# A decoder layer on eight cores: the rotation of K against V moved to the V side and to GpSimd, with another order of calls

### Which function is being tuned?

```python
# per batch row: x is 128 tokens x 512
Xn = layernorm(layernorm(x)) * gamma + beta
Q, K, V = split(Xn @ W_in + b_in, 3)
K, V = rotary(K), rotary(V)                    # first 256 of 512 columns
A = sum over tokens of (K / |K|) * (V / |V|)
A = 0.5 * A + 0.5
x = x + (A * Q) @ W_out + b_out + X            # X: the normed input
x = x + attention(layernorm(x), ctx, ctx)      # 32 query heads, 8 key-value heads
x = x + ffn(layernorm(x))                      # top 2 of 8 adapters, 2048 hidden
```

### What does the change do?

GpSimd turns V by the double angle, with a swap of neighbouring columns, as soon as V is kept. VectorE multiplies K with V and K with the turned V; the folds are gone. The sum over tokens reads two operands in place of three, and the table of shares has 7 columns in place of 11. The double-angle tables are made in the same place of `rope`, with the cosine-sine product doubled. All lists of calls stand in another order.

```diff
+                tab.step(pool.tensor_tensor(sin, ffn_scratch[:, 0:ROT], ffn_scratch[:, ROT:2 * ROT], ALU.subtract))
+                tab.link(pool.tensor_tensor(cos, cos, cos, ALU.add))
+            def turn_v(g, b):
+                pool.wait_ge(v_kept.sem, v_kept.count(g, b + 1))
+                v, by_cos = KV[g][:, b, 1, 0:ROT], turned_v[:, b, :]
+                by_sin = KV[g][:, b, 0, 0:ROT]
+                if g:
+                    pool.wait_ge(kv_used.sem, kv_used.count(0, b + 1))
+                tab.step(pool.tensor_tensor(by_cos, v, sin, ALU.mult))
+                for o in range(2):
+                    tab.step(pool.tensor_tensor(by_sin[:, o::2], v[:, 1 - o::2], cos[:, o::2], ALU.mult))
+                tab.wait()
+                pool.tensor_tensor(by_cos, by_cos, by_sin, ALU.add).then_inc(v_turned.sem, 1)
...
             def multiply_kv(g, b):
                 dve.wait_ge(norms.sem, norms.count(g, 2 * (b + 1)))
+                dve.wait_ge(v_turned.sem, v_turned.count(g, b + 1))
                 k, v = KV_B[g][b][0], KV[g][:, b, 1, :]
                 l1.link(dve.tensor_tensor(KV[g][:, b, 0, :], k[:, :], v[:, :], ALU.mult))
-                for o in range(2):
-                    last = dve.tensor_tensor(v[:, o:ROT:2], k[:, 1 - o:ROT:2], v[:, o:ROT:2], ALU.mult)
-                last.then_inc(kv_used.sem, 1)
-            def fold_kv(g, b):
-                by_cos, by_sin = KV[g][:, b, 1, ROT:2 * ROT], KV[g][:, b, 1, 0:ROT]
-                dve.tensor_tensor(by_cos, KV[g][:, b, 0, 0:ROT], sin, ALU.mult)
-                dve.tensor_tensor(by_sin, by_sin, cos, ALU.mult).then_inc(pr_rdy.sem, 1)
+                dve.tensor_tensor(v[:, 0:ROT], k[:, 0:ROT], turned_v[:, b, :], ALU.mult).then_inc(kv_used.sem, 1)
...
             def sum_tokens(g, b):
-                even_odd = [(prod[:, 0, 0:ROT], 1, 1), (prod[:, 1, ROT:2 * ROT], 3, 5), (prod[:, 1, 0:ROT], 7, 9)]
+                even_odd = [(prod[:, 0, 0:ROT], 1, 1), (prod[:, 1, 0:ROT], 3, 5)]
```

The order of TensorE's calls around the first sum:

```diff
             project_q(0, 0)
+            turn_xn(1, 1)
+            project_q(0, 2)
             project_q(0, 1)
-            project_q(0, 2)
+            project_kv(1, 0, 0)
+            project_q(0, 3)
             sum_tokens(0, 0)
-            project_q(0, 3)
-            project_kv(1, 0, 0)
             project_kv(1, 0, 1)
```

More of the change, by code:

```diff
@@ L462, in _ @@
             load_x(0)
+            load_columns()
             load_piece(0)
-            load_columns()
             load_piece(1)
             load_piece(2)
-            load_piece(4)
             load_x(1)
+            load_rope()
             load_piece(3)
             load_bkv()
+            load_piece(4)
+            load_piece(6)
             load_piece(5)
-            load_piece(6)
             load_piece(7)
-            load_rope()
             load_piece(8)
+            load_bout()
             load_bq()
+            load_piece(9)
+            load_keys()
+            load_piece(11)
+            load_rows()
+            load_values()
             load_piece(10)
-            load_bout()
             load_piece(12)
-            load_piece(11)
-            load_keys()
-            load_piece(9)
             load_piece(13)
-            load_values()
+            load_piece(15)
             load_piece(14)
-            load_rows()
-            load_piece(15)
             load_piece(16)
             load_piece(17)
+            load_piece(20)
             load_piece(18)
-            load_piece(20)
             load_piece(19)
@@ L580, in low_weighted @@
                 pool.tensor_tensor(t2s[:, s, 1, :], T2[:, s, :], t2s[:, s, 0, :], ALU.subtract).then_inc(t2_lo.sem, 1)
+            query_padding()
+            value_padding()
+            norm_scales(0)
+            double_angles()
+            norm_scales(1)
             keys_ones()
[L584 to L587, removed]
             token_weights(0, 0)
-            value_padding()
+            turn_v(0, 0)
+            turn_v(0, 1)
             token_weights(0, 1)
-            token_weights(1, 0)
+            turn_v(1, 0)
             query_norm(0, 0)
             query_norm(0, 1)
+            token_weights(1, 0)
+            turn_v(1, 1)
             token_weights(1, 1)
@@ L828, in _ @@
             exps(0, 1, 5)
+            keep_values(0, 2)
             exps(0, 1, 6)
             exps(0, 1, 7)
+            make_base(1, 0)
+            make_base(1, 1)
             keep_values(0, 3)
@@ L847, in _ @@
             gelu2(0, 3)
-            high_sum(0, 2)
             gelu1(0, 4)
             high_weighted(0, 2)
+            high_sum(0, 2)
             high_weighted(0, 3)
-            gelu1(0, 5)
             high_sum(0, 3)
             gelu2(0, 4)
-            high_weights(18)
+            gelu1(0, 5)
             gelu2(0, 5)
             gelu1(0, 6)
-            high_sum(0, 4)
             gelu1(0, 7)
-            gelu2(0, 6)
             high_weighted(0, 4)
             high_weighted(0, 5)
+            gelu2(0, 6)
+            high_sum(0, 4)
             gelu2(0, 7)
-            high_weights(19)
             high_sum(0, 5)
+            high_weights(18)
+            second_queries(1, 0, 1)
+            load_gelu()
+            gelu1(0, 8)
             high_weighted(0, 6)
[L867 to L870, removed]
             gelu1(0, 9)
             high_weighted(0, 7)
+            high_sum(0, 6)
             second_queries(1, 1, 0)
             high_sum(0, 7)
+            gelu2(0, 8)
             gelu2(0, 9)
+            high_weighted(0, 8)
             gelu1(0, 10)
+            high_weighted(0, 9)
             gelu1(0, 11)
-            high_weighted(0, 8)
-            high_weighted(0, 9)
             high_sum(0, 8)
@@ L887, in _ @@
             high_weighted(0, 11)
+            high_sum(0, 10)
+            high_sum(0, 11)
             gelu2(0, 12)
-            high_sum(0, 10)
             gelu1(0, 13)
-            high_sum(0, 11)
+            high_weights(19)
             gelu2(0, 13)
+            high_sum(0, 12)
+            gelu1(0, 14)
             second_queries(1, 1, 1)
-            gelu1(0, 14)
-            high_sum(0, 12)
             gelu1(0, 15)
+            high_sum(0, 13)
+            high_weighted(0, 12)
             gelu2(0, 14)
-            high_weighted(0, 12)
             gelu2(0, 15)
-            high_weighted(0, 13)
             exps(1, 0, 0)
             exps(1, 0, 1)
+            high_weighted(0, 13)
             exps(1, 0, 2)
             exps(1, 0, 3)
-            high_sum(0, 13)
-            high_weighted(0, 14)
+            high_sum(0, 14)
+            high_sum(0, 15)
             exps(1, 0, 4)
             exps(1, 0, 5)
-            high_sum(0, 14)
+            high_weighted(0, 14)
             exps(1, 0, 6)
-            high_sum(0, 15)
             exps(1, 0, 7)
             high_weighted(0, 15)
+            high_weights(20)
             exps(1, 1, 0)
@@ L936, in _ @@
             gelu2(1, 3)
-            high_sum(1, 2)
             gelu1(1, 4)
-            gelu1(1, 5)
             high_weighted(1, 2)
             high_weighted(1, 3)
+            high_sum(1, 2)
             gelu2(1, 4)
+            high_sum(1, 3)
+            gelu1(1, 5)
             gelu2(1, 5)
-            high_sum(1, 3)
+            high_sum(1, 4)
+            high_weighted(1, 4)
             gelu1(1, 6)
-            high_sum(1, 4)
-            load_gelu()
             gelu1(1, 7)
-            high_weighted(1, 4)
+            gelu2(1, 6)
+            high_sum(1, 5)
             high_weighted(1, 5)
-            gelu2(1, 6)
+            high_weighted(1, 6)
+            gelu1(1, 8)
             gelu2(1, 7)
-            high_sum(1, 5)
             high_sum(1, 6)
-            high_weighted(1, 6)
+            high_sum(1, 7)
+            gelu2(1, 8)
+            gelu1(1, 9)
+            gelu1(1, 10)
             high_weighted(1, 7)
[L957 to L960, removed]
+            high_weighted(1, 8)
+            high_sum(1, 8)
             gelu2(1, 9)
-            gelu1(1, 10)
-            high_weighted(1, 8)
+            gelu2(1, 10)
+            high_sum(1, 9)
             gelu1(1, 11)
-            high_sum(1, 8)
-            high_sum(1, 9)
             high_weighted(1, 9)
-            gelu2(1, 10)
-            high_sum(1, 10)
-            gelu2(1, 11)
             high_weighted(1, 10)
             gelu1(1, 12)
+            gelu2(1, 11)
+            gelu1(1, 13)
             high_weighted(1, 11)
-            gelu1(1, 13)
+            high_sum(1, 10)
+            high_sum(1, 11)
             gelu2(1, 12)
@@ L977, in _ @@
             gelu1(1, 14)
-            high_sum(1, 11)
+            gelu1(1, 15)
+            high_weighted(1, 12)
+            high_weighted(1, 13)
+            gelu2(1, 14)
             high_sum(1, 12)
             high_sum(1, 13)
[L981 to L984, removed]
             gelu2(1, 15)
-            high_sum(1, 14)
             high_weighted(1, 14)
             high_weighted(1, 15)
+            high_sum(1, 14)
             high_sum(1, 15)
@@ L1422, in _ @@
```

(216 more changed lines are left out.)

199 lines of the change are left out of this document (88 added, 111 removed).

### What does the profiler show before the change?

The page is one execution under the profiler, slowest core; times in us unless marked ns, Lnnn a source line. Parts: engine busy times, 40 slices in busy tenths (PEclk is TensorE's granted clock), DMA queues, the critical chain, the costliest instruction groups (busy, mean ns, idle before and its releaser), DMA issues.

```text
span 243.9 us, 5131 instructions; the slowest of 8 cores (237.9 to 243.9 us)
## 1 busy us (share of the span) xinstructions
PE 226.0 (93%) x1961; PEld 153.6 (63%) x1961; DVE 169.7 (70%) x388; ACT 133.2 (55%) x278; POOL 52.2 (21%) x95
## 2 busy tenths in 40 slices
PE   6789999999998787499999999999999999999994
PEld 6634674566765432368889895444557868867651
DVE  3677757679765999676898889677796546445253
ACT  2395895259416876062988777743012765555320
POOL 6508910211000010200323324311100222222230
PEclk9999999999857999959999999999999999999999
DMA  6997004990089100540810000000002000000002
GB/s 144 280 320 209 0 7 106 186 251 0 3 192 315 55 0 0 194 154 0 276 70 4 0 3 3 1 0 3 0 3 86 0 3 1 3 0 4 0 0 86
DMA packets 10703, 18.06 MB, mean 74 GB/s; under 512 B 4020, under 2 KB 5044, under 8 KB 10040
## 3 DMA queue, kind: packets, MB, share of 16 engines
q1 hardware_dynamic: 10680, 17.75, 26.0%
HBM read 16.70 MB, written 1.05 MB: 73 GB/s over the span
## 4 chain that ended last, share of the span: by engine, by line
PE 74%; DVE 15%; POOL 3%; DMA 2%; ACT 2%; issue 2%; DVEq 0%; ACTq 0%; POOLq 0%
PE bank L1763 18%; PE bank L1806 16%; PE bank L1585 4%; PE bank L1783 3%; PE bank L1567 3%; PE bank L1650 3%; PE bank L1695 3%; DVE Qp L1102 3%; PE bank L1768 3%; PE bank L1769 3%; PE bank L1711 3%; DVE w L1013 3%; PE bank L1603 3%; DVE stat L1018 2%; DMA X<-in_x 2%; PE bank L1675 2%
## 5 line engine op out<-in xcount | busy, mean ns | idle before, releaser
L1763 PE MATMUL bank<-xnT_then_h3T,w 128*128 128x256 f16 x384 | 49.0, 282 | 0.0
L1806 PE MATMUL bank<-w_in_and_w_out_then_w,hs 128*128 128x512 f16 x192 | 45.8, 379 | 0.0
L580 POOL TENSOR_TENSOR ffn_scratch<-ffn_scratch 128x256 f16<-128x256 f32 x32 | 25.4, 805 | 88.0 <-ACT ffn_scratch L756 88.0
L1763 PEld LDWEIGHTS bank<-xnT_then_h3T,w 128*128 128x128 f16 x384 | 38.2, 101 | 5.8
L749 ACT ACTIVATE OUT<-bank,cols 128x256 f32<-128x256 f32 x64 | 28.6, 469 | 23.0 <-PE bank L1769 17.8
L1806 PEld LDWEIGHTS bank<-w_in_and_w_out_then_w,hs 128*128 128x128 f16 x192 | 18.0, 98 | 18.4 <-issue 1.6
L1205 DVE TENSOR_TENSOR ffn_scratch<-OUT,rhoB 128x256 f32<-128x256 f32 x32 | 14.7, 458 | 20.8 <-ACT OUT L749 13.2
L1102 DVE TENSOR_REDUCE Qp<-bank 128x4 f32<-128x512 f32 x32 | 20.0, 684 | 0.3 <-PE bank L1675 0.3
L1219 DVE TENSOR_TENSOR hs<-ffn_scratch,hs 128x256 f16<-128x256 f32 x32 | 13.9, 433 | 8.0 <-ACT hs L760 7.8
L1013 DVE SCALAR_TENSOR_TENSOR w_in_and_w_out_then_w<-region_b,w_in_and_w_out_then_w 128x1024 f16<-128x1024 f32 (+2 forms) x13 | 16.4, 1281 | 1.4 <-ACT w_in_and_w_out_then_w L643 1.3
L1768 PE MATMUL bank<-zT,lb1h 128*128 128x256 f16 x64 | 16.3, 273 | 0.0
(11 more groups left out here) (227 smaller groups left out, 446.5 us busy)
## 6 DMA issues: line engine op xcount, KB each, us to landing
region_b<-in_w2t SPq DMA_DIRECT2D x4, 1024.0 KB, 7.7
hs<-in_w1t SPq DMA_DIRECT2D x3, 1024.0 KB, 6.7
X<-in_x SPq DMA_DIRECT2D x2, 512.0 KB, 8.5
hs<-in_w_in SPq DMA_DIRECT2D x2, 512.0 KB, 7.3
region_b<-in_w_in SPq DMA_DIRECT2D x2, 512.0 KB, 11.2
region_b<-in_w_out SPq DMA_DIRECT2D x2, 512.0 KB, 13.5
region_b<-in_b1t SPq DMA_DIRECT2D x2, 512.0 KB, 7.2
region_b<-in_w1t SPq DMA_DIRECT2D x1, 1024.0 KB, 9.8
```

The costliest lines, as they stand in the source:

```text
L580: pool.tensor_tensor(t2s[:, s, 1, :], T2[:, s, :], t2s[:, s, 0, :], ALU.subtract).then_inc(t2_lo.sem, 1)
L1763: mm(HB[g][c][:, 0:T], w1[:, wp, k, cs], h3T[:, xp, k, :], start=(k == 0 and (xp, wp) == PASSES[0]), stop=False, skip_group_check=True)
L1806: mm(bank[:, :], hs[:, xp, c, b * S:(b + 1) * S], w2[:, wp, c, :], start=(c == 0 and (xp, wp) == PASSES[0]), stop=False, skip_group_check= ...
```

### How long did it take before?

| | before |
|---|---|
| median of 3 runs | 245.77 us (244.28 to 247.76) |
| the profiled execution | 245.81 us |
| its span, on the slowest core | 243.9 us |
| TensorE busy | 226.0 us, 93% of the span |
| VectorE busy | 169.7 us, 70% |
| ScalarE busy | 133.2 us, 55% |
| GpSimd busy | 52.2 us, 21% |
| TensorE's share of the chain that ended last | 74% |
| VectorE's share of it | 15% |

### What did the forecast say?

The prediction took TensorE to bound the kernel, busy for 93% of the span, with VectorE the limit only from 80 to 100 us. It summed 245.8 - 2.0 (TensorE) - 0.8 (VectorE) = 243.0 us, range 239.0 to 247.5 us.

### What happened to the run time?

New time over old: 0.9874, so faster.

| | before | after |
|---|---|---|
| median of 9 runs each | 245.39 us | 241.98 us |
| ratio | | 0.9874, 95% interval 0.9835 to 0.9913 |
| the profiled execution | 245.81 us | 240.53 us |
| its span, slowest core | 243.9 us | 238.7 us |
| TensorE busy in it | 226.0 us | 220.9 us |

A forecast was written before the change was run, and what follows sets the result against it.

The forecast's parts named there:

- TensorE drops 2.0 us, and nearly all lie on the path: Token sums: two of six groups dropped, four fewer matmuls saving 0.5 us each sum, 2.0 us in all, nearly whole.
- the clock of 0.74 in that stretch: TensorE's mean clock from 60 to 80 us before; a repeat in gaps of the new order would cost 3 us.
- VectorE saves 3.7 us, of which 0.8 count: Products and folds: 0.9 us saved per batch row, 3.7 us for four; perhaps 0.8 us count before 100 us.
- the limit from 80 to 100 us: Only in this stretch was VectorE taken as the limit: 18.95 of 20 us busy, TensorE 15.49.
- The turn just fits in front of the first sum: First row: turn from about 29 to 32.3 us on GpSimd, with 2.6 us of other matmuls ahead of the sum.
- The new order counts as nothing on average: Reordered lists of calls in the whole kernel: no gain or loss counted in the forecast time.
- The prediction's strongest rival: Late first-row product delays queries and output projection 3 us, clock gaps cost 3 more: 251 us; slower by over 2%: 0.06.

### Why was the prediction right, and where it was wrong?

The gain has two causes, both shown. The first is work taken from TensorE: each of the four sums over the tokens lost four of its twelve two-column float32 matmuls, in stretches in which TensorE has hardly any idle time. With these matmuls put back into the changed kernel, and nothing else, the time rose from 241.9 to 243.8 us and the mean over the cores from 237.5 to 240.1 us; the whole change had brought that mean down from 240.8 us, so this is most of the gain in the mean. The second is the new order of calls: alone, with the old arithmetic, it brought the time from 245.9 to 243.6 us, though the mean by 0.6 us only, and without it the new arithmetic gained nothing. Why it helps the slowest core more than the mean is shown only in part.

The forecast of 243.0 us was 1.0 us above the 241.98 us measured. That it came so near is in part luck: of the 4.1 us between 245.9 and 241.9 us, 2.3 came with the new order, forecast as nothing, and 1.8 with the arithmetic, forecast as 2.8.

- **TensorE drops 2.0 us, and nearly all lie on the path.** Right. Each sum's two-column part fell from 1.47 to 1.00 us, so 0.47 us for each sum and 1.9 us in all. With the same time filled by other matmuls the mean over the cores rose by 1.7 us.
- **Left out of the sum: the clock.** In the kernel before, six of eight cores fell to 1.2 GHz somewhere between 62 and 76 us, after at least 6 us in which TensorE had been almost fully busy; in the changed kernel two cores fell in the answering stretch, and five of the others later, for 3 to 4 us at a time. The mean granted clock rose from 0.974 to 0.986. With the narrow matmuls put back it was six again, and the mean granted clock went from 0.9855 to 0.9785; with wide float16 matmuls of the same length in their place it was 0.9878, and the mean span was 0.8 us (0.2 to 1.3) shorter. The prediction took the clock of 0.74 in that stretch only as a danger that gaps might repeat, not as a cost that fewer narrow matmuls would reduce. The Trainium skill, "TensorE: Matmul & The Clock Gate", section "What's actually happening", says that the clock follows how busy TensorE has been recently. By busy time alone the trace disagrees: 7.92 of 8 us were busy ahead of the fall to a mean of 0.60 in the next 8 us. In these runs the kind of matmul counted too.
- **VectorE saves 3.7 us, of which 0.8 count.** The mechanism was right and the size, as far as the runs show it, too small. With 3.8 us of VectorE work added again the mean over the cores rose by 1.6 us, and by 0.7 us on the cores whose clock stayed up. The gap comes in part from the first sum, where TensorE then waited 0.45 us for VectorE, which it does not in the changed kernel. And the forecast held VectorE for the limit from 80 to 100 us only, by a core whose clock had fallen from 60 to 80 us and whose VectorE was busy for 13.16 of those 20 us; on a core whose clock had not fallen it was 17.41 us, and TensorE 17.50.
- **The turn just fits in front of the first sum.** Right in the new order: TensorE had other matmuls until the second product was done, and began the first sum 3 us later than before without a wait. The projection that hangs on it started at 39.0 us on average, 38.7 before. The turn took 2.95 us, forecast 3.3, and the four turns 10.7 us of GpSimd, forecast 13.
- **The new order counts as nothing on average.** This was the wrong step. With the old arithmetic in the new order the kernel took 243.6 us against 245.9, though the mean over the cores fell by 0.6 us only, and the time is that of the slowest core: in its profile the first matmuls of K and V start more evenly, at 12.0 to 13.1 us and not at 11.8 to 14.2. And the new arithmetic in the old order gained nothing: the mean over the cores was 241.3 us against 240.8. There VectorE stood 5.7 us for the turn and TensorE 2.7 us for VectorE, and the clock of TensorE fell to 0.55 and 0.60 in two stretches of 4 us right after; the first output projection came about 5 us later. The prediction's strongest rival was a late product that holds up the queries and the projection, with gaps in which the clock falls. It feared this for the new order; it came in the old one, and the new order is what kept it away.

The shares don't add up exactly. Taking the arithmetic out of the changed kernel as a whole costs 2.7 us of the mean, while putting back TensorE's part alone (2.5 us) and VectorE's part alone (1.6 us) make 4.1: each time that is added to one engine hides part of the other's, and the version with the old arithmetic has no turn to wait for. Why the cores start more evenly in the new order was not tried, but the traces show where the late ones lose their time: the first statistics of x wait for its load. In the kernel before, core 4 has them at 4.08 us and its first matmul of K and V at 11.8; core 2 has

```profile
6.45 0.69 DVE L1018 BATCH_NORM_STATS2 stat<-X 128x6 f32<-128x512 f32 x1 [3.38 <-DMA X<-in_x]
```

and its first matmul at 14.2. In the three profiles with the old order 9 of 24 cores begin these statistics later than 6 us, in the five with the new order none of 40; the latest is at 5.85.

### What carries over to other kernels?

Ask of small matmuls not only how long they take but what TensorE's clock does in the microseconds after them: here 16 narrow float32 matmuls in all cost 1.7 us by their length and about 0.8 us by the clock. An operation moved to a slower engine needs other work placed between its start and its reader, so test such a change together with its new order and apart from it: here one without the other gained nothing in the mean, or 0.6 of 3.3 us. Where the time is that of the slowest of eight cores, look at the mean over the cores as well, since a change may move only one of the two.

### What was not expected of the hardware?

- TensorE's clock fell from 2.4 to 1.2 GHz in stretches in which TensorE was hardly ever idle. On core 4 of the kernel before it was busy for 1.00 of each microsecond from 61 to 66 us, with 0.97 in the one before, and the clock went to 0.71 in the microsecond from 63 us and to 0.50 in the next. Two cores with the same work, 0 and 1, kept their full clock there and fell near 97 us instead.
- GpSimd and VectorE operations take longer side by side. The two half-width, strided products of the turn took 0.98 us for the second row in the changed kernel, beside VectorE products that read PSUM; 1.46 us for the first row, beside VectorE's split of the normed input; and 1.88 us in the old order beside the same split. The two splits took 2.06 us there and 1.29 us in the kernel before. And in that run a GpSimd operation on one element per partition, 0.19 us elsewhere, took 2.31 us beside VectorE's split of a weight piece, which took 2.28 us as it does elsewhere (2.29 us in the kernel before):

```profile
34.56 2.28 DVE L1032 SCALAR_TENSOR_TENSOR w_in_and_w_out_then_w<-region_b,w_in_and_w_out_then_w 128x2048 f16<-128x2048 f32 x1
34.58 2.31 POOL L577 TENSOR_TENSOR wn<-ss 128x1 f32<-128x1 f32 x1
```

The Trainium skill, "GPSIMD Engine Reference", section "1. Specifications", gives GpSimd's SBUF interfaces as shared with VectorE, with contention against VectorE instructions with two SBUF inputs; these rows agree.
